# Transformer layer on one core: q and k kept per token, stacks filled by transposing transfers

## Chip, core and metric

The kernel runs on one core of a Trainium2 chip. The metric is device time in microseconds of one execution, the median over the runs. The engines' names in the rows: PE is TensorE, PEld its weight load, DVE is VectorE, ACT is ScalarE, POOL is GpSimd, and SP is the engine that issues most transfers; a row with SPq or ACTq is such an issue.

## What is computed

Eight sequences of 512 tokens with 128 features pass through one layer: layer norm, attention with 16 heads of 8 features, in which q, k and v are normed per head, a residual, a second layer norm, and a gated feed-forward part with 384 hidden features, again with a residual.

```
x = x + attn(layernorm(x));  x = x + ffn(layernorm(x))
attn:  q = headnorm(x @ Wq + bq) * q_scale + q_bias      (k, v alike)
       probs = softmax(q k^T * 8 ** -0.5);  out = (probs @ v) @ Wo + bo
ffn:   h = silu(x @ w_gate^T) * (x @ w_up^T);  out = h @ w_down^T    (weights: int / 127)
```

## The kernel before

Five engine programs run side by side, tied by semaphores. A turn handles the attention of one sequence i; beside it run the feed-forward part of sequence i - 1 (pieces whose names begin with `b_`) and the preparation of later ones: v of i + 1 (`a_`) and q and k of i + 2 (`e_`). The first turn has pieces of its own, turns 1 to 5 are alike ("loop"), turn 6 is "near" and the last one is worked in halves.

A turn has 16 units, one for 4 heads and 128 keys. For each unit TensorE makes 4 score products (L995) in fp16 from the stacks `qst` and `kst`. In a stack each head has 32 rows: 8 of a high fp16 part, 8 of a copy, 8 of a low part (what the high part leaves), 8 for a shift. ScalarE takes the exponential of the scores into `probs` in two instructions, of 1536 and 512 columns (L846). TensorE multiplies `probs` with `vaug`, v with a column of ones (`times_v`, 4 products, L1010), one unit later. Scores for the next unit need the banks that the larger exponential has read. Between scores and `times_v`, and behind `times_v`, TensorE does side pieces; the tables SIDE, FIRST_SIDE and LAST_SIDE name for each unit what stands ahead of `times_v` and what behind it. A piece is made of steps of four matmuls; "b_d/34" is steps 3 and 4 of the product with Wd.

q and k go this way before: product (`e_q`, `e_k`), `centred` (L1225, scale by the token's norm, plus bias), squares (L1251), sums and a chain of nine small instructions for 1/sqrt (L1284 to L1305), `heads_normed` (L1331) per token; in the next turn TensorE transposes the result (L922, pieces `a_rq` and `a_rk`), VectorE scales and shifts it out of PSUM (`affined`, L1340), casts the high part (L1364) and takes the low part (L1368). SP stores both parts to DRAM (`parts_dram`) and loads the stacks from there (L547), four loads of 256 KB a turn. The first sequence takes the same way in the prologue, with ScalarE and DMAs by single groups.

VectorE works its list in the written order of `turn`: statistics of layer norm 1, sums of attention (L1391), division (L1399, L1403), transposing (L1413), layer norm 2 (L1469, L1209), copies of its transposed result (L1479, L1481), then silu (L1487) and the product with up (L1494) for three hidden blocks, and the result (L1500). GpSimd makes the powers for the layer norms (L655, L657), the squares of v (L661) and residual plus output bias (L668).

## Time and profile before

| | us |
|---|---|
| median of 3 runs | 317.02 |
| lowest, highest | 317.01, 317.66 |
| profiled execution | 317.63 |
| its span | 315.9 |
| busy: TensorE / ScalarE / VectorE / GpSimd | 291.0 / 269.0 / 238.3 / 50.5 |

The span runs from the first to the last instruction of the profiled execution; busy times are within it. A turn is counted here from the start of its first exponential. The share of busy time is an average over the prologue, the eight turns and the end; what bounds the kernel is read from a turn.

### The profile page before, as it was taken

To read this page: it belongs to the slowest core of one execution; us is meant where nothing else is said; L and a number is where in the kernel's file an instruction comes from. 1 tells how busy PE (TensorE), PEld (TensorE's weight loads), DVE (VectorE), ACT (ScalarE), POOL (GpSimd) and SP (SyncE) were. 2 spreads that over 40 slices of the span, in tenths; PEclk is the share of its full clock that TensorE was granted. 3 is DMA by queue.
4 is the path that set the end of the run, shared out by engine and by line. 5 is a ranking of instruction groups with operands and counts; after the bars stand their busy time and mean duration, and the time that the engine had idled before them with its cause. 6 is when DMAs were issued, how large, how long until landed. Compare 5 with 4: busy or idle time off the path is not lost. (4 is left out here: it accounts for less than half of the span.)

```text
span 315.9 us, 10900 instructions
## 1 busy us (share of the span) xinstructions
PE 291.0 (92%) x4278; PEld 131.9 (42%) x4278; DVE 238.3 (75%) x641; ACT 269.0 (85%) x302; POOL 50.5 (16%) x93
## 2 busy tenths in 40 slices
PE   7887969899999999999999999999998999799986
PEld 7873321243344433543354325343442324344565
DVE  4998999269968898769966996799775683544564
ACT  3527977999988999899989998999989998999911
POOL 7610120041003200050004100410022010300110
PEclk9999997999999999999999999999999999999999
DMA  7444150223305140415013230423031402200001
GB/s 189 118 130 154 42 183 13 68 70 102 102 4 170 61 143 3 120 46 178 21 58 108 100 100 0 134 78 121 0 103 62 141 0 73 67 2 2 36 2 36
DMA packets 21719, 24.80 MB, mean 79 GB/s; under 512 B 2096, under 2 KB 17712, under 8 KB 21680
## 3 DMA queue, kind: packets, MB, share of 16 engines
q1 hardware_dynamic: 21104, 23.59, 24.0%
q10 hardware_dynamic: 576, 0.69, 0.6%
q8 instruction: 25, 0.41, 0.6%
q14 instruction: 14, 0.11, 0.1%
HBM read 15.36 MB, written 8.65 MB: 76 GB/s over the span
## 5 line engine op out<-in xcount | busy, mean ns | idle before, releaser
L846 ACT ACTIVATE probs<-scores 128x1536 f32<-128x1536 f32 (+1 forms) x256 | 248.4, 1025 | 22.4 <-PE scores L995 17.5
L1010 PE MATMUL oacc<-probs,vaug 128*32 128x512 f32 x896 | 118.9, 603 | 3.6 <-DVE sums_t L1391 1.9
L995 PE MATMUL scores<-qst,kst 32*128 32x512 f16 x448 | 44.4, 386 | 8.0 <-ACT probs L846 6.1
L995 PEld LDWEIGHTS scores<-qst,kst 32*128 32x128 f16 x448 | 11.3, 91 | 78.7 <-ACT probs L846 73.8
L655 POOL TENSOR_SCALAR ve<-mv 128x4 f32<-128x4 f32 (+1 forms) x17 | 4.2, 246 | 215.6 <-DVE v_c L1225 131.8
L929 PE MATMUL side<-x2T_parts,gu_parts 128*32 128x512 f16 x504 | 36.0, 381 | 0.2 <-DVE x2T_parts L1481 0.2
L929 PE MATMUL side<-wqkv,xT 128*32 128x128 f32 x736 | 30.0, 278 | 1.8 <-DMA xT<-in_xT 0.9
L1010 PEld LDWEIGHTS oacc<-probs,vaug 128*32 128x32 f32 x896 | 23.5, 109 | 17.9 <-ACT probs L846 12.0
L1391 DVE STREAM_TRANSPOSE sums_t<-oacc 128x512 f32<-128x512 f32 (+1 forms) x18 | 11.8, 657 | 17.1 <-PE oacc L1010 10.0
L929 PE MATMUL side<-wdT,hT 128*32 128x128 f32 x672 | 24.2, 275 | 0.0
L929 PEld LDWEIGHTS side<-wqkv,xT 128*32 128x32 f32 x736 | 18.3, 109 | 14.1 <-issue 13.0
L929 PEld LDWEIGHTS side<-wdT,hT 128*32 128x32 f32 x672 | 17.9, 110 | 11.1 <-issue 8.9
L929 PEld LDWEIGHTS side<-x2T_parts,gu_parts 128*32 128x32 f16 x504 | 11.9, 96 | 22.5 <-issue 11.4
L657 POOL TENSOR_TENSOR rs<-ve,neg_half 128x4 f32<-128x4 f32 (+1 forms) x17 | 18.4, 1082 | 1.4
L1225 DVE SCALAR_TENSOR_TENSOR qk_c<-side,rs,wqkv 128x128 f32<-128x128 f32 x64 | 17.7, 342 | 0.7 <-issue 0.6
L1487 DVE SCALAR_TENSOR_TENSOR ga<-th,side 128x512 f32<-128x512 f32 x21 | 14.4, 688 | 4.8 <-ACT th L810 4.3
L1038 PE MATMUL oacc<-probs,vaug 128*32 128x256 f32 x256 | 16.9, 382 | 0.2
L1469 DVE TENSOR_TENSOR x<-side,x_bo 128x512 f32<-128x512 f32 x7 | 4.8, 692 | 15.8 <-PE side L929 15.8
L883 PE MATMUL scores<-ident 128*128 128x128 f32 x102 | 14.8, 302 | 1.8 <-POOL ident L634 1.8
L1500 DVE TENSOR_TENSOR y<-side,x 128x512 f32<-128x512 f32 x7 | 4.8, 690 | 14.7 <-PE side L929 14.7
L1494 DVE TENSOR_TENSOR hT<-side,ga 128x512 f32<-128x512 f32 x21 | 14.4, 687 | 1.4 <-PE side L929 1.2
L883 PEld LDWEIGHTS scores<-ident 128*128 128x128 f32 x102 | 13.4, 210 | 2.7 <-POOL ident L634 1.8
(176 smaller groups left out, 323.3 us busy)
## 6 DMA issues: line engine op xcount, KB each, us to landing
parts_dram<-parts SPq DMA_DIRECT2D x16, 256.0 KB, 2.5
qst<-parts_dram SPq DMA_DIRECT2D x15, 256.0 KB, 2.7
kst<-parts_dram SPq DMA_DIRECT2D x15, 256.0 KB, 3.0
x_res<-in_x SPq DMA_DIRECT2D x8, 256.0 KB, 3.5
parts_dram<-parts SPq DMA_DIRECT2D x16, 128.0 KB, 1.9
x_in<-in_x SPq DMA_DIRECT2D x7, 256.0 KB, 2.8
xT<-in_xT SPq DMA_DIRECT2D x7, 256.0 KB, 2.7
out_dram<-y SPq DMA_DIRECT2D x7, 256.0 KB, 2.1
```

Of the source, the lines that this page charges most:

```text
L657: pool.tensor_tensor(out=rs[:, ts], in0=ve[:, ts], in1=neg_half[:, ts], op=ALU.pow).then_inc(rs_done, 1)
L846: act.activation(out, src, ACT.Exp).then_inc(exp_done, 1)
L883: pe.matmul(out, ident[:, :], ident[:, :], start=True, stop=True)
L929: last = pe.matmul(out[cols, :], weights[:, cols], moving, start=start, stop=stop)
L995: last = pe.matmul(scores[:, j if j < TRIPLE else TRIPLE + u % 2, :], kst[r, g, kt * P:(kt + 1) * P], qst[r, g, :], start=True, stop=True)
L1010: last = pe.matmul(oacc[STRIP * j:STRIP * (j + 1), :], vaug[:, kt, NG * g + j, :], probs[:, kt, j, :], start=first, stop=last_of_half)
L1038: last = pe.matmul(oacc[STRIP * j:STRIP * (j + 1), half_cols[qh]], vaug[:, kt, NG * g + j, :], probs[:, kt, j, cols], start=(kt == 0 and k ...
L1225: last = dve.scalar_tensor_tensor(out=out[:, t, :], in0=bank[:, t * D:(t + 1) * D], scalar=rs1[:, t:t + 1], in1=wqkv[:, bias, :], op0=ALU. ...
L1391: dve.transpose(sums_t[:, blocks, :], oacc[:, cols].rearrange("p (b q) -> p b q", q=STRIP))\
L1469: dve.tensor_tensor(out=x2[:, :, :], in0=side[:, bank_index(phase, "b_Wo"), :].rearrange("p (t d) -> p t d", t=NT), in1=x_bo[:, :, :], op= ...
L1487: dve.scalar_tensor_tensor(out=ga[:, j, :], in0=th[:, j, :], scalar=1.0, in1=gate, op0=ALU.add, op1=ALU.mult)\
L1494: dve.tensor_tensor(out=hT[:, j, :], in0=up, in1=ga[:, j, :], op=ALU.mult)\
```

## The change

q and k stay with one token per partition all the way. `centred` writes them by head groups; GpSimd multiplies with the scale row (`scaled`); VectorE multiplies with the 1/sqrt (`normed`); GpSimd adds the bias row (`shifted`); VectorE writes high part, copy and low part into `tok`, an fp16 array with the slots of the stacks side by side in each token's row. SP then fills `qst` and `kst` from `tok` by `dma_start_transpose`, SBUF to SBUF, two transfers of 256 KB per half stack. `parts_dram`, its stores, TensorE's transposes of q and k, and `affined` are gone. q and k are made one turn ahead instead of two, so products, norm and parts all lie in the turn before their use. The factors that GpSimd worked out as single columns become rows of eight (`head_rows`), and VectorE works out their joint exponent (`joint_exponent`).

The first sequence goes by head groups: group 0 is normed, shifted and split on VectorE, turned by TensorE through PSUM (`own_turns`), and copied to the stacks by ScalarE (q) and VectorE (k); groups 1 to 3 follow by transposing transfers (`load_own`), each awaited at its first unit. The squares of the first q and k stay on ScalarE. In the first turn `times_v` begins in unit 3 (FIRST_TIMES_V), and the output bias product moves to side bank 0, for which `a_k` waits. The tables of side pieces are written anew; in the last turn gate and up pieces change places.

```diff
-        3: (["b_Wo/012"], []),
-        4: (["e_q/0", "b_Wo/3", "e_q/1"], []),
+        3: (["b_Wo", "a_v/01"], []),
+        4: (["a_v/23"], []),
...
-        14: (["b_d/34"], ["b_d/5"]),
-        15: (["b_d/6789AB"], [])}
+        14: (["b_d/234567"], ["b_d/8"]),
+        15: (["b_d/9AB"], [])}
...
+FIRST_TIMES_V = {3: [0], 4: [1, 2], 5: [3, 4]}
...
+                for w, stack in ((0, qst), (1, kst)):
+                    sp.dma_start_transpose(turned(stack, gs), tok_cols(w, gs)).then_inc(loaded, 16)
...
+            def own_scale(w):
+                pool.wait_ge(qkc_done, w + 1)
+                pool.tensor_tensor(out=side_of(qk_s, w), in0=side_of(qk_c, w), in1=side_row(0, w), op=ALU.mult)                    .then_inc(own_scaled, 1)
...
+            def scaled(b, w):
+                pool.wait_ge(qkc_done, 2 * b + w + 1)
...
+                pool.tensor_tensor(out=side_of(qk_s, w), in0=side_of(qk_c, w), in1=side_row(0, w), op=ALU.mult)                    .then_inc(scaled_done, 1)
+
+            def shifted(b, w):
+                pool.wait_ge(normed_done, side_step(b, w))
+                pool.tensor_tensor(out=side_of(qk_f, w), in0=side_of(qk_n, w), in1=side_row(1, w), op=ALU.add)                    .then_inc(shifted_done, 1)
...
             def turn(i, phase):
+                if "b" in PHASES[phase]:
+                    residual(i - 1)
+                if "a" in PHASES[phase]:
+                    scaled(i + 1, 0)
+                    scaled(i + 1, 1)
+                if "b" in PHASES[phase]:
+                    norm_power(i - 1, mv2, ve2, rs2, mv2_done, ve2_done, rs2_done)
+                if "a" in PHASES[phase]:
+                    v_squares(i + 1)
+                    shifted(i + 1, 0)
+                    shifted(i + 1, 1)
...
+            def normed(b, w):
                 dve.wait_ge(rsqrt_done, b + 1)
...
+                dve.wait_ge(scaled_done, side_step(b, w))
+                dve.tensor_tensor(out=side_of(qk_n, w), in0=side_of(qk_s, w), in1=side_roots(w), op=ALU.mult)                   .then_inc(normed_done, 1)
+
+            def high_part(b, w):
+                dve.wait_ge(shifted_done, side_step(b, w))
...
+                dve.tensor_copy(side_slot(HIGHS, w), side_of(qk_f, w)).then_inc(tok_high, 1)
+
+            def copied_part(b, w):
+                dve.wait_ge(tok_high, side_step(b, w))
+                dve.tensor_copy(side_slot(COPIES, w), side_slot(HIGHS, w)).then_inc(tok_copied, 1)
+
+            def low_part(b, w):
+                dve.wait_ge(tok_high, side_step(b, w))
+                dve.tensor_tensor(out=side_slot(LOWS, w), in0=side_of(qk_f, w), in1=side_slot(HIGHS, w),
+                                  op=ALU.subtract).then_inc(tok_low, 1)
...
+                centred(i + 1, 0)
+                centred(i + 1, 1)
+                later_square(i + 1, 0)
+                later_square(i + 1, 1)
                 if behind:
                     ln2_stats(i - 1, phase)
...
+                centred_v(i + 1)
+                sums_qk(i + 1)
+                sums_v(i + 1)
                 if behind:
                     ln2_apply(i - 1)
...
+                rsqrt_begin(i + 1)
                 if behind:
                     copy_x2T(i - 1, phase)
...
+                rsqrt_end(i + 1)
                 take_sums(i, 0)
...
+                normed(i + 1, 0)
                 if behind:
                     silu(i - 1, 0, side[:, BANK["b_g0"], :])
```

The order of VectorE around the squares of q and k (`qk_sq`), in a loop turn before: they stand among the silu instructions, late in the turn, and nothing of GpSimd waits for them.

```order
L1391 STREAM_TRANSPOSE sums_t<-oacc 128x512 [waits on_done,pv_done]
L1242 TENSOR_REDUCE v_sum<-v_sq 128x64 [waits vsq_done]
L1245 TENSOR_SCALAR hv<-v_sum 128x64 [waits vsum_done]
L1487 SCALAR_TENSOR_TENSOR ga<-th,side 128x512 [waits tanh_done]
L1251 TENSOR_TENSOR qk_sq<-qk_c 128x512 [waits qkc_done]
L1494 TENSOR_TENSOR hT<-side,ga 128x512 [waits ga_done,u_filled]
L1251 TENSOR_TENSOR qk_sq<-qk_c 128x512 [waits qkc_done]
L1487 SCALAR_TENSOR_TENSOR ga<-th,side 128x512 [waits tanh_done]
L1271 TENSOR_REDUCE qk_sum<-qk_sq 128x128 [waits later_qksq_done]
L1274 TENSOR_SCALAR hv<-qk_sum 128x128 [waits qksum_done]
L1284 TENSOR_SCALAR hy<-hv 128x192 [waits hv_v_done,hv_done]
```

The same instructions in turn 6 after the change: `qk_c` is centred and squared right behind the transposed heads (`onT`), ahead of layer norm 2 (`x`).

```order
L1460 STREAM_TRANSPOSE onT<-on_t 128x512 [waits Wo_filled,on_done]
L1270 SCALAR_TENSOR_TENSOR qk_c<-side,rs,wqkv 128x4x32 [waits scaled_done,rs1_done,q_filled]
L1270 SCALAR_TENSOR_TENSOR qk_c<-side,rs,wqkv 128x4x32 x3
L1270 SCALAR_TENSOR_TENSOR qk_c<-side,rs,wqkv 128x4x32 [waits scaled_done,rs1_done,k_filled]
L1270 SCALAR_TENSOR_TENSOR qk_c<-side,rs,wqkv 128x4x32 x3
L1293 TENSOR_TENSOR qk_sq<-qk_c 128x512 [waits qkc_done] x2
L1516 TENSOR_TENSOR x<-side,x_bo 128x512 [waits xbo_done,Wo_filled]
L1230 BN_STATS stats<-x 128x6 [waits x2_done]
L1230 BN_STATS stats<-x 128x6 x3
L1233 BN_AGGR mv<-stats 128x2 [waits stats2_done] x4
```

The squares have moved from the end of the turn into its first third, and layer norm 2 now stands behind them.

GpSimd's list for turn 6 before, from the squares of v to the residual of the next turn:

```order
L661 TENSOR_TENSOR v_sq<-v_c 128x512 [waits vc_done]
L668 TENSOR_TENSOR x_bo<-x_res,bo_row 128x512 [waits x2_done,xres_loaded]
L655 TENSOR_SCALAR ve<-mv 128x4 [waits mv2_done]
L657 TENSOR_TENSOR rs<-ve,neg_half 128x4 [waits ve2_done]
L668 TENSOR_TENSOR x_bo<-x_res,bo_row 128x512 [waits x2_done,xres_loaded]
```

and after, from the residual on:

```order
L677 TENSOR_TENSOR x_bo<-x_res,bo_row 128x512 [waits x2_done,xres_loaded]
L732 TENSOR_TENSOR qk_s<-qk_c,rows 128x512 [waits normed_done,qkc_done] x2
L664 TENSOR_SCALAR ve<-mv 128x4 [waits mv2_done]
L666 TENSOR_TENSOR rs<-ve,neg_half 128x4 [waits ve2_done]
L670 TENSOR_TENSOR v_sq<-v_c 128x512 [waits vc_done]
L736 TENSOR_TENSOR qk_f<-qk_n,rows 128x512 [waits normed_done] x2
```

Two instructions on `qk_c` have come ahead of the powers for layer norm 2, two on `qk_n` behind the squares of v.

TensorE in units 3 and 4 of turn 6, before: Wo's product (`wo,onT`) is split over two units.

```order
L995 MATMUL scores<-qst,kst 128x512 [waits exp_done]
L995 MATMUL scores<-qst,kst 128x512 x3
L929 MATMUL side<-wo,onT 32x128 [waits onT_done,qkf_done]
L929 MATMUL side<-wo,onT 32x128 x11
L1010 MATMUL oacc<-probs,vaug 32x512 [waits exp_done]
L1010 MATMUL oacc<-probs,vaug 32x512 x3
L995 MATMUL scores<-qst,kst 128x512 [waits exp_done]
L995 MATMUL scores<-qst,kst 128x512 x3
L929 MATMUL side<-wo,onT 32x128 x4
L1010 MATMUL oacc<-probs,vaug 32x512 [waits exp_done]
L1010 MATMUL oacc<-probs,vaug 32x512 x3
```

After: all of Wo and half of v's product (`wqkv,xT`) lie between two score products.

```order
L985 MATMUL scores<-qst,kst 128x512 [waits exp_done]
L985 MATMUL scores<-qst,kst 128x512 x3
L924 MATMUL side<-wo,onT 32x128 [waits onT_done,qkc_done]
L924 MATMUL side<-wo,onT 32x128 x15
L924 MATMUL side<-wqkv,xT 32x128 [waits xT_loaded,qkc_done]
L924 MATMUL side<-wqkv,xT 32x128 x7
L1000 MATMUL oacc<-probs,vaug 32x512 [waits exp_done]
L1000 MATMUL oacc<-probs,vaug 32x512 x3
L985 MATMUL scores<-qst,kst 128x512 [waits exp_done]
L985 MATMUL scores<-qst,kst 128x512 x3
```

Unit 3 has grown from three side steps to six; unit 4 holds two steps of v.

## Rows read from the trace of the kernel before

**Rows 1.** windows of all engines: start:end, length, busy (instructions), granted clock, DMA.

```profile
24.71:60.83 36.12, 28.31 (x304) 8.63 (x305) 29.67 (x85) 31.02 (x32) 2.76 (x3) 0.95 0.26 78
163.12:197.09 33.97, 33.27 (x504) 13.58 (x506) 28.25 (x75) 32.27 (x36) 5.07 (x6) 1.00 0.26 85
```

**Rows 2.** ScalarE timeline: start, us, line, operation [idle before <-what ended it].

```profile
24.71 1.45 ACT L846 ACTIVATE probs<-scores 128x1536 f32<-128x1536 f32 x1 [4.58 <-PE scores L995]
...
163.12 1.45 ACT L846 ACTIVATE probs<-scores 128x1536 f32<-128x1536 f32 x1 [0.69 <-PE scores L995]
...
197.09 1.45 ACT L846 ACTIVATE probs<-scores 128x1536 f32<-128x1536 f32 x1 [0.69 <-PE scores L995]
...
265.55 1.45 ACT L846 ACTIVATE probs<-scores 128x1536 f32<-128x1536 f32 x1 [0.70 <-PE scores L1022]
```

**Rows 3.** TensorE timeline, end of the turn from 163.12.

```profile
194.34 1.52 PE L929 MATMUL side<-wdT,hT 128*32 128x128 f32 x48
195.68 1.04 PE L1010 MATMUL oacc<-probs,vaug 128*32 128x512 f32 x8
196.65 0.40 PE L995 MATMUL scores<-qst,kst 32*128 32x512 f16 x4
```

**Rows 4.** VectorE timeline, turn from 163.12.

```profile
164.46 0.72 DVE L1391 STREAM_TRANSPOSE sums_t<-oacc 128x512 f32<-128x512 f32 x1 [0.17 <-PE oacc L1010]
...
186.38 0.26 DVE L1284 TENSOR_SCALAR hy<-hv 128x192 int32<-128x192 int32 x1
...
189.52 0.42 DVE L1403 TENSOR_TENSOR on_t<-sums_t,rinv 128x256 f32<-128x256 f32 x1
189.86 0.68 DVE L1494 TENSOR_TENSOR hT<-side,ga 128x512 f32<-128x512 f32 x1
```

**Rows 5.** VectorE groups by form: busy us, mean ns | idle before <-releaser.

```profile
L1331 DVE TENSOR_TENSOR qk_n<-qk_c,hy 128x512 f32<-128x512 f32 x16 | 10.4, 688 | 0.3
...
L1368 DVE TENSOR_TENSOR parts<-qk_f,parts 128x1024 f16<-128x1024 f32 x7 | 9.3, 1324 | 0.0
...
L1340 DVE TENSOR_SCALAR qk_f<-side,q_aff 128x512 f32<-128x512 f32 x7 | 5.6, 801 | 0.0
L1340 DVE TENSOR_SCALAR qk_f<-side,k_aff 128x512 f32<-128x512 f32 x7 | 5.4, 775 | 0.0
...
L1364 DVE CAST parts<-qk_f 128x1024 f16<-128x1024 f32 x7 | 4.8, 686 | 0.1
```

**Rows 6.** GpSimd timeline, three places.

```profile
39.63 1.51 POOL L661 TENSOR_TENSOR v_sq<-v_c 128x512 f32<-128x512 f32 x1
...
235.22 1.04 POOL L661 TENSOR_TENSOR v_sq<-v_c 128x512 f32<-128x512 f32 x1 [25.51 <-DVE v_c L1225]
236.22 1.46 POOL L668 TENSOR_TENSOR x_bo<-x_res,bo_row 128x512 f32<-128x512 f32 x1
...
253.03 1.28 POOL L668 TENSOR_TENSOR x_bo<-x_res,bo_row 128x512 f32<-128x512 f32 x1 [9.38 <-DMA x_res<-in_x]
```

**Rows 7.** VectorE timeline, the same three places.

```profile
40.27 1.94 DVE L1368 TENSOR_TENSOR parts<-qk_f,parts 128x1024 f16<-128x1024 f32 x1
...
235.43 1.11 DVE L1403 TENSOR_TENSOR on_t<-sums_t,rinv 128x256 f32<-128x256 f32 x1
...
253.18 1.25 DVE L1284 TENSOR_SCALAR hy<-hv 128x192 int32<-128x192 int32 x1
```

**Rows 8.** DMA issues: queue, operation, count, KB each, median us to landing.

```profile
qst<-parts_dram SPq DMA_DIRECT2D x15, 256.0 KB, 2.7
kst<-parts_dram SPq DMA_DIRECT2D x15, 256.0 KB, 3.0
```

**Rows 9.** VectorE timeline, last link of the first rsqrt chain.

```profile
16.33 0.29 DVE L1305 SCALAR_TENSOR_TENSOR hy<-ht,hy 128x128 f32<-128x128 f32 x1
```

**Rows 10.** GpSimd timeline, two links of the factors' chain.

```profile
12.07 0.19 POOL L698 TENSOR_SCALAR joint_half<-joint 128x1 f32<-128x1 int32 x1
12.35 0.19 POOL L699 TENSOR_TENSOR expo_fit<-expo_gap,joint_half 128x1 f32<-128x1 f32 x1
```

More of the change, by code:

```diff
@@ L196, in occupants_before, with side_step @@
     return [(p, sequence_of(p, i - 1)) for p in sorted(lasts)]
[L199 to L206 removed]
+def side_step(b, w):
+    return 2 * (b - 1) + w + 1
 def at_least(eng, sem, value):
@@ L1100, in turn @@
                         half_times_v(u - 1)
-                    elif u >= 1 or phase != "first":
+                    elif phase == "first" and u < NT + 2:
+                        for n in FIRST_TIMES_V.get(u, []):
+                            times_v(i, n)
+                    else:
                         times_v(i, u - 1)
@@ L1230, in centred @@
             def centred(b, w):
-                name, sem_f = (("e_q", q_filled), ("e_k", k_filled))[w]
+                name, sem_f = (("a_q", q_filled), ("a_k", k_filled))[w]
                 dve.wait_ge(sem_f, b + 1)
-                scaled_with_bias(b, qk_c[:, w, :, :], side[:, BANK[name], :], 3 + w).then_inc(qkc_done, 1)
+                dve.wait_ge(rs1_done, b + 1)
+                if isinstance(b, int) and b == 1:
+                    dve.wait_ge(own_scaled, w + 1)
+                elif not (isinstance(b, int) and b == 0):
+                    dve.wait_ge(scaled_done, side_step(b, w) - 2)
+                for t in range(NT):
+                    last = dve.scalar_tensor_tensor(
+                        out=qk_c[:, w, :, t, :],
+                        in0=side[:, BANK[name], t * D:(t + 1) * D].rearrange("p (g c) -> p g c", g=NG),
+                        scalar=rs1[:, t:t + 1], in1=wqkv[:, 3 + w, :].rearrange("p (g c) -> p g c", g=NG),
+                        op0=ALU.mult, op1=ALU.add)
+                last.then_inc(qkc_done, 1)
             def centred_v(b):
@@ L1371, in fill_v, with own_k_stack @@
+            def own_k_stack():
+                dve.wait_ge(own_turned, 2)
+                dve.tensor_copy(kst[:, 0, :], scores[:, TRIPLE + 1, :]).then_inc(own_k_stacked, 1)
             def fill_v(b, half):
@@ L1547, in turn @@
             def turn(i, phase):
-                early, ahead, behind = (k in PHASES[phase] for k in "eab")
+                early, behind = (k in PHASES[phase] for k in "eb")
                 with dve.If(needs_max > 0):
@@ L1588, in turn @@
                 fill_v(i, 1)
-                if ahead:
-                    affined(i + 1, 0)
-                    centred_v(i + 1)
                 if behind:
```

706 lines of the change are left out of this document (327 added, 379 removed).

## Prediction

> **What bounds the kernel now.** I read the windows first, then the waits of each engine. In the loop turn from 163.12 to 197.09 us ScalarE works 32.27 of 33.97 us, TensorE 33.27, VectorE 28.25 [rows 1]. ScalarE's list (16 pairs of exponentials, 3 tanh) is fixed, and the change leaves it alone. What is lost is about 1.7 us a turn, in ScalarE's idle times. The reader is to see that every one of them ends on `scores` of TensorE: 0.69 at 163.12 and again at 197.09 [rows 2]. TensorE's own timeline says why: ahead of the second one stand 48 small matmuls (1.52 us) and times_v (1.04) between two scores [rows 3]. A unit of 1.95 us has room for about three side steps of 0.22; six overrun it. So one bound is which pieces share a unit. The six loop turns last (265.55 - 60.83) / 6 = 34.12 us each [rows 1, 2].
>
> The second bound lies one level below. VectorE takes the sums 1.34 us after the turn starts (164.46) and writes the last hidden tile at 189.86 + 0.68, which is 27.42 us after it [rows 4]. TensorE has then 33.97 - 27.42 = 6.55 us left for the product with Wd, its times_v and scores. Before, the norm of q and k for two turns ahead comes partly behind that point, so that it hides; the chain ahead of it is not tight.
>
> Before the loop, the first exponential starts at 24.71 with 4.58 us of idle time ahead of it, and the first turn lasts 36.12 with ScalarE busy 31.02 [rows 1, 2].
>
> **The sum is made against the profiled execution**, 317.63 us (span 315.9); it is 0.6 above the median of the runs, and I take 0.6 off at the end.
>
> **Loop turn, what goes and comes on VectorE.** Gone are `affined` (0.80 + 0.78), `heads_normed` (2 x 0.69), the cast (0.69) and the low part (1.22 by its usual row; the mean of 1.32 holds one long one): 4.9 us [rows 5]. New are `normed` and `low_part`, four instructions with two SBUF inputs of 512 columns (0.69 each, as L1331), and two casts and two copies of 512 columns. These four no row shows in this strided form; from half of the 1024-column cast (0.35) up to a full 0.69 each. I take the lower end, since the same cast runs at that rate. Together 4.2 us (upper end 5.5), so the busy time hardly moves. Gone from TensorE are the eight transposes of `qk_n` in each turn, but with the new tables Wo and half of v stand together in unit 3, six steps, and unit 14 holds seven; both overrun, as rows 3 show for six. TensorE's static overrun stays about 1.6 us a turn. No gain there.
>
> What moves is where the work stands. Now q and k of the next sequence are normed in the same turn, and nearly all of VectorE's list lies ahead of the last hidden tile: start 1.34, then 27.4 less 2.5 (fill of v, result, statistics) of work, and some 1.7 of waits for TensorE and for the two `shifted` of GpSimd. That ends at 27.9 instead of 27.4. With the same 6.6 behind it the turn is 34.5: **+0.4** against 34.12, if nothing else collides.
>
> **What collides.** GpSimd's `scaled` for q starts as soon as VectorE has centred q, the one for k 1.28 us later at the earliest; at the same time VectorE squares q and k, both inputs from SBUF, right on the chain. The trace before has three places where a GpSimd instruction with SBUF inputs meets such a VectorE one: 39.63 against the low part, 235.22 against `on_t`, 253.03 against the rsqrt seed [rows 6, 7]. In each the VectorE instruction lasts until the GpSimd one is over: `on_t` 1.11 instead of 0.42 [rows 4, 7], the seed 1.25 instead of 0.26, the low part 1.94 instead of 1.22. No row shows such a pair passing freely. Laid out in the new turn (T its start): q centred T+4.9, `scaled` q until 6.2; the square of q wants 5.9, gets 6.2 and ends 6.8; `scaled` k until at least 7.5, and 7.7 with the stretch of 0.18 that x_bo took at 236.22; the square of k then ends at 8.3 instead of 7.1. The price is **1.2 us a turn**. Wo's product, for which the next VectorE step waits, is done at about 7.1, so nothing hides it, and the six TensorE steps of x2T, gate and up wait for the same chain. Lower bound 0.3 (only the rest of the first `scaled`), upper 1.8 (casts and copies at the full price add to it). The turn is then 34.5 + 1.2 = 35.7, or +1.6: 6 x 1.6 = **+9.6**.
>
> The Trainium skill (page "SBUF — State Buffer", section "Who interferes with whom") says that a VectorE instruction with two SBUF inputs contends with a GpSimd one that reads SBUF, and that the one that issued first keeps the shared ports for its whole length while the other stands still. Rows 6 and 7 agree: `on_t`, asked for at 235.43, runs its usual 0.42 only at the end. Had the two merely slowed each other, the price would be about half.
>
> **The stacks.** `tok` is complete about 0.6 us ahead of the last hidden tile, T+28.5 with the collision, and the next turn's first scores come at T+35.3. Two transposing transfers of 256 KB lie between. No row shows one. The nearest are the plain loads of the same stacks, of the same size: 2.7 and 3.0 us to landing [rows 8]; with the two issues some 4. Between 2 and 3 us to spare: cost 0, and one us for each us beyond it, seven times.
>
> On these the Trainium skill differs within itself: "Advanced Engine Details and Errata", section "X-Bar Transpose (TRN2)", has transposing transfers as fast as plain ones; "VectorE: DVE Perf Modes", section "The three transpose paths", gives 1309 ns for one 128x128 block, by which one transfer of eight would be some 10.5 us, an estimate. No row here shows either; the second is the third rival below.
>
> **First scores.** VectorE ends the rsqrt chain at 16.62 [rows 9], about 16.9 with the links of `joint_exponent`. Then only a quarter of the columns goes on: norm and shift of 256 columns (0.42 each, by `on_t`), two copies of about 0.3, the low part 0.42; TensorE's eight turns, about 1.0; `centred_v` and the copy of kst, 1.8; scores 0.4. First exponential near 21.2, or -3.5. But `own_scale` is 2 x 1.28 on GpSimd, from about 13.4: `joint_exponent` ends near 9.8 (an estimate), and thirteen links follow, 0.28 from one to the next as in the chain that they replace [rows 10]. It runs beside the rsqrt chain, which has two SBUF inputs in most of its links: the seed waits about 0.6, the next link about 1.0. I take **-1.9** (bounds -3.8 and -1.0).
>
> **First turn.** About 5.1 us of its 36.12 ScalarE does not work [rows 1]. The second set of q, k and the transposes leave it, and with them some 3.9 of idle time; `a_k` waiting for the bias product (0.9) and double times_v in units 4 and 5 (0.85) come in, and some 0.25 stays: -2.4. `scaled` against the squares (1.2) and `own_shift` against VectorE (0.3) take 1.5 of it: **-0.9** (bounds -2.6 and 0). The tail's reordering I put at 0, +-0.5.
>
> Sum: 317.63 - 1.9 - 0.9 + 9.6 = 324.4; less 0.6, **323.8**. With a turn of 35.1 to 36.2 and the bounds of the front this forecast reaches from 320 to 328.
>
> **Rivals.**
> First, faster: the squares pass. The mechanism is the front alone, paid once: -3.5 and -2.4, and 6 x 0.4 = +2.4: 314.1, less 0.6, 313.5. For it: an instruction that squares one tensor reads one address twice, and no row of before has that on VectorE beside GpSimd. Against it: the three meetings, one of them with a single SBUF input. It decides if the collision costs under 0.6 a turn. If TensorE's static limit alone held (turn 34.1, all of the front), 317.63 - 3.8 - 2.6 = 311.2, or 310.6.
> Second, the collision costs half: turn 35.1, front -2.7 and -1.6, 317.63 - 4.3 + 6.0 = 319.3, or 318.7: slower still, by little.
> Third, slower by far: transposing transfers take three times the 3.0 of the plain load. 0.8 of issue (an estimate) and 9.0 against 6.8 is 3.0 late at each of seven turn starts: +21, 345. It decides from 6 us to landing; nothing in the trace speaks for it but that no such transfer is there.
>
> **Chances.** Forecast 0.42; the squares pass 0.33; TensorE's limit alone 0.06; half price 0.11; late stacks 0.05; between these, within the measurement, 0.03. A measurement of this kernel tells about 0.2% from no change. Faster by over that: 0.40; within: 0.06; slower: 0.54. The range 311.5 to 328.5 leaves out the late stacks, the best case and the ends of the others, some 2 in 10. The forecast's own range, 320 to 328, holds about 0.4, since both signs are open.
>
> **What would show it.** The collision: VectorE's squares at 1.0 us or more in the loop instead of 0.68, ending with GpSimd's `scaled`, and turns of 35.7. The front: first exponential near 22.8 (near 21.2 if the chain passes), first turn near 35.2. The stacks: no ScalarE idle time at a turn's start beyond 0.7 that ends on a transfer. VectorE's end: last hidden tile 29.1 after the turn's start. Wrong would be the forecast if squares keep 0.68, if TensorE has the slack that I deny it in units 3 and 14, or if the strided casts cost the full 0.69.

## The result and the profile after

The changed kernel takes 331.75 us (median of 4 runs, 331.48 to 332.04); the kernel before took 317.01 beside it. The ratio is 1.046, with an interval of 1.044 to 1.048. The forecast was 323.8 with a range up to 328.5: the sign is right, the size is less than half (6.8 of 14.7 us), and the time lies outside the range.

The span went from 315.9 to 330.3 us, 14.4 more. By the same marks as before the prediction (starts of first exponentials):

| stretch | before | after | measured | predicted |
|---|---|---|---|---|
| to the first exponential | 24.71 | 22.41 | -2.3 | -1.9 |
| first turn | 36.12 | 37.63 | +1.5 | -0.9 |
| turns 1 to 6 | 204.72 | 218.86 | +14.1 | +9.6 |
| last turn and end | 50.35 | 51.4 | +1.0 | 0 |

Windows of all engines after, the same two stretches as [rows 1] (columns as there):

```profile
22.41:60.04 37.63, 27.97 (x296) 8.34 (x300) 30.89 (x92) 31.02 (x33) 13.59 (x13) 0.91 0.30 62
170.12:206.39 36.27, 32.65 (x496) 12.70 (x500) 28.86 (x78) 32.24 (x35) 10.37 (x10) 1.00 0.25 58
```

The loop turn is 2.3 us longer than in [rows 1]. ScalarE's work in it is the same (32.24 against 32.27), TensorE's 0.6 less, VectorE's 0.6 more; GpSimd's has doubled, 5.07 to 10.37. No engine is full. What grew is waiting, and ScalarE's own timeline shows where (start, us, line, operation, idle time before and what ended it):

```profile
30.23 1.94 ACT L845 ACTIVATE probs<-scores 128x1536 f32<-128x1536 f32 x2 [1.95 <-PE scores L985]
...
174.22 3.92 ACT L845 ACTIVATE probs<-scores 128x1536 f32<-128x1536 f32 x4 [0.19 <-PE scores L985]
178.83 5.83 ACT L845 ACTIVATE probs<-scores 128x1536 f32<-128x1536 f32 x6 [0.69 <-PE scores L985]
186.27 3.88 ACT L845 ACTIVATE probs<-scores 128x1536 f32<-128x1536 f32 x4 [1.62 <-PE scores L985]
...
201.59 1.94 ACT L845 ACTIVATE probs<-scores 128x1536 f32<-128x1536 f32 x2 [0.44 <-PE scores L985]
204.44 3.92 ACT L845 ACTIVATE probs<-scores 128x1536 f32<-128x1536 f32 x4 [0.91 <-PE scores L985]
```

A row of 5.83 us holds three units. From 170.12 to 206.39 the idle times are 0.19, 0.69, 1.62, 0.44 and 0.91: 3.85 us. The 0.69 and 0.91 come from TensorE's units 3 and 14, which hold six and seven side steps. The 1.62 ahead of unit 7 and the 0.44 ahead of unit 14 are of another kind: TensorE itself waited, the second time in unit 13, which holds only two side steps. Its timeline, and VectorE's and GpSimd's in the same turn:

```profile
185.25 0.66 PE L917 MATMUL side<-ident,x2n 128*128 128x128 f32 x4 [1.42 <-DVE x2n L1239]
...
199.72 0.64 PE L924 MATMUL side<-wdT,hT 128*32 128x128 f32 x16 [0.55 <-DVE hT L1541]
```

```profile
176.08 2.66 DVE L1293 TENSOR_TENSOR qk_sq<-qk_c 128x512 f32<-128x512 f32 x2
...
182.91 0.39 DVE L1316 TENSOR_SCALAR head_v<-head_sum 128x128 f32<-128x128 f32 x1
...
198.89 0.69 DVE L1541 TENSOR_TENSOR hT<-side,ga 128x512 f32<-128x512 f32 x1
```

```profile
175.22 2.98 POOL L732 TENSOR_TENSOR qk_s<-qk_c,rows 128x512 f32<-128x512 f32 x2 [5.26 <-DVE qk_c L1270]
...
182.18 1.04 POOL L670 TENSOR_TENSOR v_sq<-v_c 128x512 f32<-128x512 f32 x1
```

The two squares take 2.66 us, and beside them stand GpSimd's two `scaled`, 2.98. The second square ends at 178.74; its usual 0.68 before that is 178.06, within 0.14 of the end of the second `scaled` at 178.20. TensorE then waits 1.42 us for `x2n`, the normed input of layer norm 2, which the squares have pushed back, and 0.55 us for the last hidden tile. That tile ends at 199.58, T+29.46 (T = 170.12), with 6.81 us behind it. Predicted were T+29.1 and 6.6.

The group of `scaled` and the DMA issues of the page after, and SP's own timeline, for the transposing transfers:

```profile
L732 POOL TENSOR_TENSOR qk_s<-qk_c,rows 128x512 f32<-128x512 f32 x14 | 20.9, 1512 | 40.2 <-DVE qk_c L1270 40.2
...
qst<-tok SPq DMA_TRANSPOSE x17, 3.3
kst<-tok SPq DMA_TRANSPOSE x17, 3.2
```

```profile
162.79 1.25 SPq L560 DMA_TRANSPOSE qst<-tok  x1
164.09 1.32 SPq L560 DMA_TRANSPOSE kst<-tok  x1
165.68 0.36 SPq L571 DMA_DIRECT2D x_res<-in_x  x1
```

A transposing transfer lands in 3.2 to 3.3 us, against 3.0 and 2.7 for the plain load [rows 8]. Its issue holds SP's queue for 1.25 to 1.32 us here, where the plain `x_res` takes 0.36. Still no idle time of ScalarE in a loop turn ends on a transfer.

### The profile page after: what moved, and what is told of

The parts are those of the page before. It is cut to its first block, busy times and chain, and to the rows that moved or that the text cites. A ratio compares the mean times of both kernels' runs of the same rounds, so it can differ in the third digit from the quotient of the medians.

```text
span 330.3 us, 10875 instructions
## 1 busy us (share of the span) xinstructions
PE 287.3 (87%) x4242; PEld 128.3 (39%) x4242; DVE 246.4 (75%) x664; ACT 267.1 (81%) x300; POOL 91.2 (28%) x113
## 3 DMA queue, kind: packets, MB, share of 16 engines
HBM read 7.23 MB, written 2.10 MB: 28 GB/s over the span
## 4 chain that ended last, share of the span: by engine, by line
PE 43%; DVE 24%; ACT 22%; issue 9%; DVEq 0%; ACTq 0%; POOL 0%; POOLq 0%
ACT probs L845 21%; PE side L924 14%; PE oacc L1000 10%; PE scores L985 7%; DVE qk_c L1270 4%; DVE qk_sq L1293 3%; PE oacc L1028 3%; PE scores L882 3%; DVE head_sum L1312 2%; DVE v_c L1255 2%; DVE x2n L1239 2%; PE side L917 1%; DVE hT L1541 1%; PE scores L1012 1%; DVE head_sum L1284 1%
## 5 line engine op out<-in xcount | busy, mean ns | idle before, releaser
L924 PE MATMUL side<-x2T_parts,gu_parts 128*32 128x512 f16 x504 | 39.2, 382 | 0.5 <-DVE x2T_parts L1528 0.3
L736 POOL TENSOR_TENSOR qk_f<-qk_n,rows 128x512 f32<-128x512 f32 x14 | 18.1, 1290 | 60.4 <-DVE qk_n L1374 60.4
L732 POOL TENSOR_TENSOR qk_s<-qk_c,rows 128x512 f32<-128x512 f32 x14 | 20.9, 1512 | 40.2 <-DVE qk_c L1270 40.2
L924 PEld LDWEIGHTS side<-wqkv,xT 128*32 128x32 f32 x736 | 19.6, 111 | 17.6 <-issue 17.3
L677 POOL TENSOR_TENSOR x_bo<-x_res,bo_row 128x512 f32<-128x512 f32 x8 | 10.4, 1296 | 56.4 <-DMA x_res<-in_x 56.4
L882 PE MATMUL scores<-ident 128*128 128x128 f32 x122 | 17.2, 299 | 2.3 <-POOL ident L642 1.8
L1293 DVE TENSOR_TENSOR qk_sq<-qk_c 128x512 f32<-128x512 f32 x14 | 18.1, 1331 | 0.0
L1028 PE MATMUL oacc<-probs,vaug 128*32 128x256 f32 x256 | 16.9, 382 | 0.9 <-ACT probs L845 0.8
L666 POOL TENSOR_TENSOR rs<-ve,neg_half 128x4 f32<-128x4 f32 (+1 forms) x17 | 17.2, 1014 | 1.4
```

Of the source, the lines that this page charges most:

```text
L666: pool.tensor_tensor(out=rs[:, ts], in0=ve[:, ts], in1=neg_half[:, ts], op=ALU.pow).then_inc(rs_done, 1)
L732: pool.tensor_tensor(out=side_of(qk_s, w), in0=side_of(qk_c, w), in1=side_row(0, w), op=ALU.mult) .then_inc(scaled_done, 1)
L736: pool.tensor_tensor(out=side_of(qk_f, w), in0=side_of(qk_n, w), in1=side_row(1, w), op=ALU.add) .then_inc(shifted_done, 1)
L882: pe.matmul(out, ident[:, :], ident[:, :], start=True, stop=True)
L924: last = pe.matmul(out[cols, :], weights[:, cols], moving, start=start, stop=stop)
L1028: last = pe.matmul(oacc[STRIP * j:STRIP * (j + 1), half_cols[qh]], vaug[:, kt, NG * g + j, :], probs[:, kt, j, cols], start=(kt == 0 and k ...
```

## The experiments

Each ran beside the kernel before on its own chip; to compare across chips the ratios serve. Loop turns are taken from one transposing of the heads (`onT`) to the next.

**The squares ahead of `scaled`.** GpSimd waits until both squares are written.

```diff
 def scaled(b, w):
     pool.wait_ge(qkc_done, 2 * b + w + 1)
+    pool.wait_ge(later_qksq_done, 2 * b)
```

> One added wait in GpSimd's scaled: it starts only when VectorE has squared both q and k of that sequence, so the two no longer run side by side. Theory A (the collision is on the chain of VectorE, and the turn waits for that chain): the two squares go back from 2.66 to about 1.3 us, the loop turn from 36.27 to 35.0 us, the whole from 331.75 to about 324 (six turns of 1.3). Rival B (TensorE's new tables set the turn, and what the squares lose is hidden): squares back to 1.3, turn still within 0.2 of 36.27, whole above 330.

Measured: ratio 1.028 (1.022 to 1.033), loop turn 35.47, last hidden tile 0.80 us earlier, idle time in unit 7 down from 1.62 to 0.82. VectorE and GpSimd in one turn:

```profile
172.39 1.28 DVE L1294 TENSOR_TENSOR qk_sq<-qk_c 128x512 f32<-128x512 f32 x2
...
178.02 0.79 DVE L1317 TENSOR_SCALAR head_v<-head_sum 128x128 f32<-128x128 f32 x1
```

```profile
177.69 1.04 POOL L670 TENSOR_TENSOR v_sq<-v_c 128x512 f32<-128x512 f32 x1
```

The squares fall from 2.66 to 1.28 us by a wait that removes no work. That GpSimd beside them is the cause is shown, and so is that the chain they stand in sets the turn, since the turn fell by as much as the last hidden tile. Of the 1.38 us only 0.80 came back: `scaled` now ends later, `v_sq` behind it starts later, and it meets `head_v`, which has one input in SBUF and takes 0.79 instead of its usual 0.23 (0.39 in the changed kernel). That is 0.40 of the missing 0.58; the rest goes ahead of it, where VectorE now comes to `v_c` before TensorE has v's product.

**Plain loads for transposing ones.** The stacks then hold tokens in the rows of features, so the scores are not those of the layer, and the exponential's input is scaled down.

```diff
-sp.dma_start_transpose(turned(stack, gs), tok_cols(w, gs))
+sp.dma_start(stack[:, gs, :], tok_cols(w, gs).rearrange("p (g s) -> p g s", s=S))
```

> The transposing transfers of the loop are replaced by plain copies of the same bytes from tok to the stacks, so the scores are of the wrong numbers (and the exponential is scaled down so that they stay finite); the work on every engine is the same. Theory A (the transfers land in time and cost nothing): turns within 0.1 us of 36.27 and 36.65, the whole within 1 us of 331.75. Rival C (the transfers are late, or hold up something behind them): at least 2 us faster. Turn 2 is 37.16 long, with 1.60 us of VectorE's idle time at its start that no semaphore ends; if the transposing transfers in flight there cause it, that time goes (about 0.9 us of the whole).

Measured: ratio 1.044 (1.043 to 1.046), loop turns 36.24 to 36.27 as with the transposing transfers. SP, the landing of the plain loads, and VectorE:

```profile
161.94 0.49 SPq L560 DMA_DIRECT2D qst<-tok  x1
```

```profile
qst<-tok SPq DMA_DIRECT2D x14, 256.0 KB, 2.3
kst<-tok SPq DMA_DIRECT2D x14, 256.0 KB, 2.5
```

```profile
97.69 0.40 DVE L1233 BATCH_NORM_AGGREGATE mv<-stats 128x2 f32<-128x6 f32 x2 [1.33 <-issue]
```

The issue falls from 1.25 to 0.49 us, the landing from 3.2 and 3.3 to 2.3 and 2.5, and the turn stays. In loop turns the transposing transfers cost nothing. VectorE's row is a side result. At the first pass of the loop's body it stands for 1.33 us on nothing that the profile shows. With the transposing transfers it was 1.60:

```profile
98.52 0.40 DVE L1233 BATCH_NORM_AGGREGATE mv<-stats 128x2 f32<-128x6 f32 x2 [1.60 <-issue]
```

In the kernel before it is 0.16, at 97.12. Most of the stall isn't the transfers'; what it is was not tried.

**The output bias product earlier in the first turn.** It had stood behind other work of VectorE, and `a_k` on TensorE needs the bank that it empties.

```diff
             own_k_stack()
+            output_bias()
...
-            output_bias()
```

> VectorE adds the output bias right behind the first copy of kst instead of behind three more groups. In the first turn ScalarE idles 1.95 us at 30.23, and TensorE's product a_k ahead of it waits for that addition (28.18 to 28.46). Theory A (that wait is the cause): the idle time at 30.23 falls to 0.5 or less and the first turn from 37.6 to about 36.2, whole -1.4. Rival B (the first turn is bound by VectorE's list behind it, up to the sums at 45.47): the idle time moves to a later unit and the whole changes by less than 0.4.

Measured: ratio 1.041 (1.039 to 1.043), the first turn about 1.6 us shorter (`onT` of turn 1 at 61.47 instead of 63.06). ScalarE in the first turn:

```profile
28.48 1.94 ACT L845 ACTIVATE probs<-scores 128x1536 f32<-128x1536 f32 x2 [0.22 <-PE scores L985]
31.57 1.94 ACT L845 ACTIVATE probs<-scores 128x1536 f32<-128x1536 f32 x2 [1.15 <-PE scores L985]
...
45.95 1.94 ACT L845 ACTIVATE probs<-scores 128x1536 f32<-128x1536 f32 x2 [1.58 <-PE scores L985]
```

The 1.95 us of idle time is gone, but 1.15 and 1.58 stand later. Both lie where TensorE's granted clock is 0.50 (28 to 31 and 45 to 48 us) and its products take nearly twice as long as elsewhere (`times_v` 1.94 at 28.77 instead of 1.07). The first turn falls by 1.6 us all the same: the early wait of `a_k` is worth that much.

The profiled execution also holds one loop turn of 37.07 instead of 36.27. A window of all engines, and TensorE's timeline, in that turn:

```profile
147.00:149.00 2.00, 1.87 (x12) 1.03 (x16) 1.88 (x6) 0.16 (x1) 0.00 (x0) 0.51 0.00 0
```

```profile
147.13 1.12 PE L917 MATMUL side<-ident,x2n 128*128 128x128 f32 x4 [1.41 <-DVE x2n L1239]
```

TensorE's granted clock is at its lower level (0.51, that is 1.2 GHz) right behind the wait for `x2n`, and the transposes take 1.12 us instead of 0.66, `times_v` behind them (148.72) 1.90 instead of 1.07. Until the wait ends the clock is 1.00. Behind the same wait of 1.42 us at 185.25 in the changed kernel it stays at 1.00. So a turn with such a wait is 0.8 us longer in some places and not in others.

**The last turn's tables as before.** `LAST_SIDE` and the order of the tail are those of the kernel before.

```diff
-        6: ([], ["b_g0", "b_u0/01"]),
-        7: ([], ["b_g1/0", "b_u0/2", "b_g1/12"]),
+        6: ([], ["b_g0"]),
+        7: ([], ["b_u0", "b_g1"]),
...
```

> The table of side pieces of the last turn and the order of VectorE and ScalarE in it as before the change. From the last turn's first exponential to the end of the span it is 51.4 us in the changed kernel, 50.35 before. If the new order of the last turn costs that, the whole falls by about 1.0; if it comes from what the turn inherits (v filled late, side by side with GpSimd), it stays within 0.3.

Measured: ratio 1.041 (1.039 to 1.043); from `onT` of the last full turn to the end 47.6 us instead of 48.6. The new order of the last turn costs its 1.0 us by itself.

**`x2n` ahead of the sums of v** (with the squares ahead of `scaled`).

```diff
                 sums_qk(i + 1)
+                ln2_apply(i - 1)
                 sums_v(i + 1)
-                ln2_apply(i - 1)
```

> The kernel of e1 (GpSimd's scaled behind VectorE's squares), and VectorE applies layer norm 2 (x2n) ahead of the sums of v instead of behind them. In e1 the turn is 35.47 us, ScalarE idles 0.82 in unit 7, where TensorE waited for x2n, and the last hidden tile ends 28.66 after the turn's start. Theory A (the turn is set by the length of VectorE's list up to the last hidden tile, which this only reorders): the idle time in unit 7 shrinks to 0.3 or less, the last hidden tile stays at 28.6 and the turn within 0.15 of 35.47. Rival D (the wait for x2n sets it): the turn falls to about 34.8.

Measured: one run, 327.27 us; loop turn 35.65, against 35.47 without it. Rival D (34.8) falls; theory A (within 0.15 of 35.47) comes near. `x2n` came earlier and ScalarE's idle time in unit 7 is gone, but VectorE copies the transposed `x2T` in its written order, now behind the sums of v and four links of the rsqrt chain: the copy ended at T+17.02 instead of 16.85, and ScalarE's tanh wait instead. Nothing was gained; the bound is the list up to the copy, not the one instruction.

**The division moved into a gap of VectorE** (with the squares ahead of `scaled`).

```diff
                     silu(i - 1, 1, side[:, BANK["b_g1"], :])
+                    divide(i, 0)
                 high_part(i + 1, 1)
...
-                divide(i, 0)
```

> The kernel of e1, and VectorE's division of the sums (0.34 + 0.42) stands ahead of the second high part, where VectorE idles 0.80 us for GpSimd's shifted, instead of between the low part and the second hidden tile. No work is taken away. Theory A (list up to the last hidden tile sets the turn): last hidden tile 0.7 earlier, turn 35.47 to about 34.75, the whole about 4 us below e1 (325.9 to 321.7). Rival B (TensorE's units 3, 13 and 14 set it): turn within 0.15 of 35.47.

Measured: ratio 1.028 (1.025 to 1.031), loop turn 35.38, only 0.09 less, where theory A had 0.7. What is late next stands in VectorE's timeline:

```profile
193.45 0.69 DVE L1542 TENSOR_TENSOR hT<-side,ga 128x512 f32<-128x512 f32 x1 [0.37 <-PE side L925]
```

The product with up now waits 0.37 us for TensorE, where VectorE had no wait. TensorE's steps there stand in units, behind ScalarE's exponentials, and ScalarE runs in this turn without a gap from unit 7 to unit 13 (182.56 to 197.37). So behind `x2T` TensorE and ScalarE hold the end nearly as tightly as VectorE's list. That time saved on VectorE there shortens the turn is refuted for all but 0.09.

**`scaled` of k behind the squares of v** (with the squares ahead of `scaled`). It runs when VectorE is in the first links of the rsqrt chain and the copy of `x2T`.

```diff
+                if w == 1:
+                    pool.wait_ge(newton, 7 * b + 3)
...
                     scaled(i + 1, 0)
-                    scaled(i + 1, 1)
...
                     v_squares(i + 1)
+                    scaled(i + 1, 1)
```

> The kernel of e1, and GpSimd does the scaling of k only behind the squares of v, when VectorE copies x2T out of PSUM; the powers for layer norm 2 and the squares of v come 1.3 us earlier. In e1 a tensor_scalar with one SBUF input (head_v) took 0.79 instead of 0.23 beside the squares of v. If GpSimd's SBUF work holds up that instruction too, it goes back to about 0.2, and the turn falls by about 0.6, to 34.9; if not, it stays at 35.47.

Measured: ratio 1.023 (1.020 to 1.026), loop turn 34.90, idle time in unit 7 0.24. GpSimd (the `scaled` of k) and VectorE:

```profile
183.53 1.28 POOL L735 TENSOR_TENSOR qk_s<-qk_c,rows 128x512 f32<-128x512 f32 x1 [3.31 <-DVE head_a L1337]
```

```profile
174.46 1.29 DVE L1296 TENSOR_TENSOR qk_sq<-qk_c 128x512 f32<-128x512 f32 x2
...
180.10 0.23 DVE L1319 TENSOR_SCALAR head_v<-head_sum 128x128 f32<-128x128 f32 x1
```

Squares and `head_v` both have their usual length, and each `scaled` takes 1.28 instead of 1.5. So the collisions together cost 36.27 - 34.90 = 1.37 us a turn, and six turns of that are 8.2 of the 14.4 us. By the ratios the whole fell by 0.023 of 317, which is 7.3 us, give or take 1.

**GpSimd only writing.** `scaled` of the changed kernel becomes one product of 32 columns and three memsets; its values are then not those of the layer.

```diff
-pool.tensor_tensor(out=side_of(qk_s, w), in0=side_of(qk_c, w), in1=side_row(0, w), op=ALU.mult)
+pool.tensor_tensor(out=qk_s[:, w, 0, 0, :], in0=qk_c[:, w, 0, 0, :], in1=qk_c[:, w, 0, 1, :], op=ALU.mult)
+pool.memset(qk_s[:, w, 0, 1:4, :], 0.5)
+pool.memset(qk_s[:, w, 1:3], 0.5)
+pool.memset(qk_s[:, w, 3:4], 0.5)
```

> The changed kernel, with scaled of the loop turns replaced on GpSimd by one tiny product and three fills of a constant, so that GpSimd writes about as long in the same place but hardly reads (the q and k of all but the first two sequences are then wrong numbers). If what holds up VectorE's squares is GpSimd's reading of SBUF, the two squares fall from 2.66 to 1.5 us or less and the turn from 36.27 towards 35; if any GpSimd work beside them does it, they stay above 2.2.

Measured: one run, 324.51 us; loop turn 34.95. VectorE, and GpSimd for q (171.27) and for k:

```profile
172.13 1.34 DVE L1296 TENSOR_TENSOR qk_sq<-qk_c 128x512 f32<-128x512 f32 x2
```

```profile
171.27 0.26 POOL L732 TENSOR_TENSOR qk_s<-qk_c 128x32 f32<-128x32 f32 x1 [5.30 <-DVE qk_c L1273]
...
172.29 0.63 POOL L732 TENSOR_TENSOR qk_s<-qk_c 128x32 f32<-128x32 f32 x1 [0.26 <-DVE qk_c L1273]
...
172.98 0.31 POOL L734 MEMSET qk_s<- 128x256 f32 x1
```

The memsets of k stand beside the second square from 172.87 to 173.44, in their usual lengths, and the squares take 1.34 us. The small product of k, which reads, takes 0.63 beside the first square, and that of q 0.26 with no square beside it. GpSimd's work is shorter here than `scaled`, 0.6 us beside the second square, but what waits is what reads: it is GpSimd's reading of SBUF that meets VectorE's, not work on GpSimd as such.

**All that helped, together:** the split `scaled`, the division in the gap, the early bias, the old tail.

> The scaling split as in e7, the division in the gap as in e6, the output bias early as in e3 and the last turn's order of before as in e4. If the gains add: turn about 34.2, first turn about 36, end 1.0 shorter, in all about 316.5, the same as before the change (317.0). If TensorE's tables put a floor at 34.6 or above: 319 or more.

Measured: 321.74 us, ratio 1.015 (1.009 to 1.021), loop turn 34.78. The gains don't add: 34.2 was expected if they did. In this turn ScalarE's idle times are 0.19, 0.69 and 0.91 behind TensorE's full units, 0.23 ahead of unit 7 and 0.41 for the last hidden tile. It is the best form found with this data flow, and still slower than before. The first turn now ends on something else. TensorE's and SP's timelines:

```profile
57.22 0.52 PE L988 MATMUL scores<-qst,kst 32*128 32x512 f16 x4 [1.97 <-DMA kst<-tok]
```

```profile
51.74 1.27 SPq L560 DMA_TRANSPOSE qst<-tok  x1
53.06 1.32 SPq L560 DMA_TRANSPOSE kst<-tok  x1
```

`tok` is complete at 51.58, SP needs 2.6 us to issue two transfers, the second lands 2.8 us after its issue ends: here the transposing transfers are on the path, once.

**The copy of `x2T` ahead of the whole rsqrt chain** (with all of the last one).

```diff
                 sums_qk(i + 1)
-                sums_v(i + 1)
                 ln2_apply(i - 1)
-                rsqrt_begin(i + 1)
+                sums_v(i + 1)
                 copy_x2T(i - 1, phase)
+                rsqrt_begin(i + 1)
                 rsqrt_end(i + 1)
                 take_sums(i, 0)
```

> The kernel of e8, and VectorE applies layer norm 2 and copies x2T ahead of the rsqrt chain (before: sums of v and the first four links stand between them); GpSimd's scaling of k waits for x2T of TensorE. No work is taken away. After e6 (a shorter list behind x2T brought only 0.09, TensorE then ended the wait) theory E is: VectorE's list sets the turn up to the copy of x2T, TensorE's gate and up products from there to the last hidden tile. It expects the copy to end 0.6 earlier in the turn (15.6 instead of 16.26 after its start) and the turn to fall by that, 34.78 to about 34.2. If VectorE's whole list up to the last hidden tile set it (theory A), the turn would stay within 0.1 of 34.78.

Measured: ratio 1.026 (1.023 to 1.030), loop turn 35.57, 0.79 more, by neither theory. The copy came 0.5 us earlier, near the 0.6 expected. TensorE and ScalarE show the new waits:

```profile
187.68 1.07 PE L1006 MATMUL oacc<-probs,vaug 128*32 128x512 f32 x8 [0.48 <-DVE sums_t L1444]
```

```profile
189.64 0.60 ACT L823 ACTIVATE th<-side 128x512 f32<-128x512 f32 x1 [0.85 <-PE side L930]
```

**The first turn rearranged on top of that.** The division last, layer norm 1's statistics between the two `normed`, GpSimd's residual behind the filling of v.

```diff
-                    ln1_stats(2)
                     sums_v(1)
...
                     normed(1, 0)
-                    divide(0, 0)
+                    ln1_stats(2)
                     normed(1, 1)
...
+                    divide(0, 0)
```

> The kernel of e9, and in the first turn VectorE's work with two SBUF inputs is taken from beside GpSimd's: the statistics of a later sequence stand beside the first shifted, the division behind the last low part, and GpSimd's x_bo waits until v is filled. In e8 on_t took 1.34 instead of 0.42 there, the low part 1.65 instead of 0.68, the fill of v 1.57 instead of 0.48, and TensorE waited 1.97 at 57.22 for the transposing transfer of kst. Expected: these three at their usual length, tok complete about 1.5 earlier, that wait below 0.7, and the whole 1 to 2 us below e9. If the transfer is late for another reason, the wait stays near 2.

Measured: ratio 1.031 (1.027 to 1.035), which overlaps with the 1.026 without it. `on_t`, the low part and `vaug` are back at 0.43, 0.68 and 0.49 us, but other instructions of VectorE now meet GpSimd (the first copied part 1.26 instead of 0.28, the second `gu_parts` 1.63 instead of 0.55). `tok` is complete at 50.97, 1.4 us earlier than in the kernel with `x2T` first, and TensorE still waits 1.86 us for `kst`, against 2.07 there. Moving a collision is not removing it.

**The sums of attention inside the rsqrt chain**, to settle why the turn rose.

```diff
                 rsqrt_begin(i + 1)
-                rsqrt_end(i + 1)
                 take_sums(i, 0)
+                rsqrt_end(i + 1)
```

> The order of e9, but take_sums stands between rsqrt_begin and rsqrt_end, so that VectorE takes the sums right behind the four first links of the chain and not behind all nine. Theory E2: e9's turn rose by 0.8 us because its sums came 0.9 us later in the turn than in e8 and TensorE's times_v (0.48 idle) and with it the gate pieces and the tanh (0.85 idle) waited for them. The sums then come about T+17.0, the idle 0.85 ahead of the tanh goes to 0.2 or less, the turn falls from 35.57 to 34.5 to 34.8, six turns give about 5 us back: 320 to 322 us. Rival F: the gate pieces are late for another reason (VectorE's list as a whole, whose hidden tiles now come behind nine links in a row): the tanh still waits 0.6 or more, the turn stays at 35.3 to 35.6, 325 to 327 us.

Measured: ratio 1.047 (1.045 to 1.049), loop turn 36.56. Both theories fall: the turn neither fell nor stayed. VectorE and TensorE:

```profile
187.69 0.72 DVE L1444 STREAM_TRANSPOSE sums_t<-oacc 128x512 f32<-128x512 f32 x1 [0.81 <-PE oacc L1006]
```

```profile
191.68 0.83 PE L930 MATMUL side<-x2T_parts,gu_parts 128*32 128x512 f16 x12 [1.69 <-DVE ga L1540]
```

The sums now come too early: VectorE waits 0.81 us for `times_v`, and with it the five links, `normed` and the first silu behind. The second gate product of TensorE, which uses the bank of the first (`BANK`: `b_g0` and `b_g1` are both 0), waits 1.69 us for that silu. So late sums alone were not what made the form with `x2T` first slower by 0.79; it was VectorE's work between the copy of `x2T` and the first silu. There too the second gate product starts (188.76) 0.05 us after that silu ends (20.10 + 0.68 behind the turn's start at 167.93), as here at 191.68. The same turn in six kernels (us after the start of its first exponential; in [rows 4] the last hidden tile before starts at 26.74, with 7.23 behind):

| kernel | copy of x2T ends | first silu starts | last hidden tile starts | turn | turn less that |
|---|---|---|---|---|---|
| changed | 17.64 | 20.60 | 28.77 | 36.27 | 7.50 |
| squares first | 16.85 | 19.80 | 27.97 | 35.47 | 7.50 |
| `scaled` split | 16.26 | 19.22 | 27.40 | 34.90 | 7.50 |
| all that helped | 16.26 | 19.22 | 27.28 | 34.78 | 7.50 |
| x2T first | 15.75 | 20.10 | 28.07 | 35.57 | 7.50 |
| sums inside | 15.75 | 21.10 | 29.06 | 36.56 | 7.50 |

The copy 0.51 earlier and four links more behind it: 20.10 - 15.75 = 4.35 instead of 2.96, so 0.88 later at the silu. In every form the turn is the last hidden tile plus 7.50. The silu ahead of `normed` would be the next form to run; it was not tried.

## Why the prediction was right in its sign and wrong in its size

**The bound: right ahead of `x2T`, too simple behind it.** The last hidden tile ends the turn: 7.50 us from its start in six kernels, whose loop turns reach from 34.78 to 36.56, and TensorE waits for it in each of them. VectorE's list sets that tile only as far as the copy of `x2T`: in the first four rows of the table the tile starts 11.0 to 11.1 us behind the copy. From there on VectorE, TensorE and ScalarE wait for each other, so that 0.76 us taken off VectorE's list returned 0.09. The collision lies ahead of the copy, so the simpler picture did no harm to its price; that is luck.

**The loop turn: the right mechanism, mis-sized (+1.6 a turn predicted, 14.1 in six turns measured instead of 9.6).** Three terms were each some 0.2 short. The collision was put at 1.2 and is 1.37: the squares' part was right, but GpSimd's later `v_sq` also holds up `head_v`, with one SBUF input, 0.39 in the changed kernel for 0.23. The list without collision was put at T+27.9 and is 28.1 (27.40 + 0.69, `scaled` split). What lies behind was taken over as 6.6 and is 6.8; that these lie so near each other is partly luck. Before, TensorE starts Wd 0.73 us after the tile is written (190.54) and waits for nothing there:

```profile
191.27 0.84 PE L929 MATMUL side<-wdT,hT 128*32 128x128 f32 x24
```

After, it starts 0.14 us behind the tile, and with the pieces in other units the rest of the turn takes 0.85 us longer. The three together are 0.6 a turn, 3.4 in six. The other 1.2 (218.86 - 6 x 36.27) is what is left of 1.5 at the entry of the loop, where `onT` follows `onT` after 37.76 us (63.06 to 100.82) and VectorE stands for the 1.60 at 98.52: a stall with no row in the trace of before from which it could have been priced, and with no cause shown here.

**The rivals.** That the squares pass is refuted by their 2.66 us, and by the 1.28 with GpSimd kept away. Half price is refuted too: 1.37 a turn, not 0.6. Late transposing transfers, priced at +21, are refuted by the plain loads that changed nothing in the loop; 3.2 to 3.3 us to landing were measured, where the prediction set its limit at 6. Of the Trainium skill's two statements cited on these, "Advanced Engine Details and Errata", section "X-Bar Transpose (TRN2)", comes nearer: 3.2 and 3.3 us against 2.3 and 2.5 for plain loads of the same bytes, not as fast, but of one size with them. The estimate of 10.5 us from "VectorE: DVE Perf Modes", section "The three transpose paths", is three times what the rows show.

**The collision's rule.** The Trainium skill, page "SBUF — State Buffer", section "Who interferes with whom", also says that a GpSimd instruction which only writes does not contend in that way, and that one-input `tensor_scalar` can enter a mode that does. The runs agree: memsets and square beside each other keep their lengths, and `head_v` takes 0.79 instead of 0.23.

**First scores: right in size, with two errors that offset each other.** -2.3 against -1.9. First exponential at 22.41; predicted near 22.8. The price of `own_scale` was right, 1.6: these two take 0.7 and 1.0 us longer than before.

```profile
12.94 0.94 DVE L1316 TENSOR_SCALAR head_v<-head_sum 128x128 f32<-128x128 f32 x1
13.91 1.19 DVE L1327 TENSOR_SCALAR head_y<-head_v 128x128 int32<-128x128 int32 x1
```

But the prediction's terms behind the chain add up to 5.1 us and not to the 4.3 that lead from 16.9 to 21.2; 4.8 were measured. The chain itself ended at 17.65, where 16.9 with the 1.6 makes 18.5.

**First turn: wrong (-0.9 predicted, +1.5 measured).** The step that failed is that `a_k`'s wait would cost 0.9 and the double `times_v` 0.85. TensorE, the clock and ScalarE in the changed kernel's first turn:

```profile
28.56 1.08 PE L924 MATMUL side<-wqkv,xT 128*32 128x128 f32 x16 [2.26 <-issue]
```

```profile
28.00:33.00 5.00, 4.44 (x44) 1.49 (x47) 4.14 (x21) 2.22 (x3) 1.51 (x2) 0.50 0.53 108
```

```profile
51.92 7.95 ACT L845 ACTIVATE probs<-scores 128x1536 f32<-128x1536 f32 x8 [0.15 <-PE scores L985]
```

`a_k` waits 2.26 us (the profile names no releaser; with the bias added early the wait is gone). Behind it the granted clock is 0.50, and TensorE's next products take twice as long: ScalarE's idle times of 1.95, 0.96 and 1.23 lie there, 4.1 us against the 1.75 of the two terms. Those 2.4 us are as much as the whole miss, and the bias added early returns 1.6 of them. There too the clock is 0.50 from 28 us on, though only until 31, so the low clock is not the wait's doing alone; its cause is not shown. The sum had a slip as well: its terms -3.9, 0.9 and 0.85 make -2.15, not -2.4.

Later `on_t`, the low part and `vaug` meet GpSimd and take 0.9, 1.0 and 1.1 us longer than usual:

```profile
49.02 1.33 DVE L1450 TENSOR_TENSOR on_t<-sums_t,rinv 128x256 f32<-128x256 f32 x1
...
51.32 1.64 DVE L1393 TENSOR_TENSOR tok<-qk_f,tok 128x512 f16<-128x512 f32 x1
...
54.35 1.57 DVE L1429 TENSOR_TENSOR vaug<-v_c,head_y 128x128 f32<-128x128 f32 x2
...
61.22 0.72 DVE L1438 STREAM_TRANSPOSE sums_t<-oacc 128x512 f32<-128x512 f32 x1 [3.25 <-PE oacc L1000]
```

No term held these 3.0 us, and the first turn didn't need one: ScalarE runs from 51.92 to the turn's end at 60.04 with hardly a gap, and VectorE then waits 3.25 us for TensorE. In the kernel with all that helped the first two stand ahead of `tok`, for whose transfer TensorE waits at 57.22.

**The tail: wrong by 1.0.** Its reordering was put at 0, +-0.5, without a row for it; put back alone, it returns 1.0 us.

**The casts and copies: right at the lower end,** 0.43 and 0.28 us.

## What to carry to other kernels

In these runs, work handed to an idle GpSimd was free only where VectorE then did nothing that met its reads of SBUF. Write both lists side by side, and count also what a moved GpSimd instruction meets next, one-input `tensor_scalar` included. Where one engine's list sets a turn, find the point up to which it does (here the copy of `x2T`), and price an edit by what it puts ahead of that point, whichever wait appears or goes on the way there; behind it, look first who waits for whom. When moving work between turns, price the first turn, the loop's entry and the last turn each by rows of its own: here they make up 4.6 (2.4, 1.2 and 1.0) of the 7.6 us by which the sum was too low; the loop turns make up 3.4, and the front gave 0.4 back.
